# Six of eight indicator matmuls issued inside the query/key loop instead of after it

**Trace summary.** How to read it: one execution, slowest core, us unless ns; L and a number is a source line. 1 busy time by engine, 2 the same in 40 slices (tenths; PEclk the granted TensorE clock), 3 DMA queues, 4 the chain that set the end, 5 groups by cost and what they waited for, 6 DMA issues and landing times.

```text
span 3074.5 us, 58020 instructions; the slowest of 8 cores (3065.8 to 3074.5 us)
## 1 busy us (share of the span) xinstructions
PE 2646.6 (86%) x22240; PEld 2094.7 (68%) x22240; DVE 898.3 (29%) x1920; ACT 527.1 (17%) x1201; POOL 1203.7 (39%) x1059
## 2 busy tenths in 40 slices
PE   0029979998899979998799978999799988999799
PEld 0018758886688847886588856887578865888567
DVE  0012342214421352224422144122522244222530
ACT  0011231113211121112211031111211123111310
POOL 1015205660356405562155503563055612565045
PEclk9999989999999999999899998999999999999999
DMA  9970230104101140103201041011402032010500
GB/s 145 187 175 1 83 110 28 56 1 138 56 29 56 38 151 6 72 13 99 94 28 56 1 158 36 28 56 56 138 15 69 1 110 83 28 43 7 166 22 28
DMA packets 48316, 205.21 MB, mean 67 GB/s; under 512 B 6040, under 2 KB 6040, under 8 KB 42928
## 3 DMA queue, kind: packets, MB, share of 16 engines
q1 hardware_dynamic: 43920, 176.20, 17.5%
q0 software_dynamic: 4128, 25.30, 5.4%
HBM read 201.61 MB, written 25.17 MB: 74 GB/s over the span
## 4 chain that ended last, share of the span: by engine, by line
PE 79%; DVE 6%; DMA 5%; issue 3%; ACT 3%; DVEq 2%; another core or an unknown queue 1%; POOL 1%; ACTq 0%; SPq 0%; POOLq 0%
PE P L436 60%; PE P L574 4%; PE P L503 3%; PE P L614 3%; PE P L518 2%; DMA Wab<-w_attn 2%; PE P L252 2%; PE P L224 1%; DMA Wexp<-w_exp 1%; DVEq L118 1%; DMA w_attn_bf<-Wab 1%; PE P L320 1%; PE P L397 1%; POOL yecA L426 1%
## 5 line engine op out<-in xcount | busy, mean ns | idle before, releaser
L426 POOL TENSOR_TENSOR yecA<-SAA,SCA 128x512 bf16<-128x512 bf16 x512 | 595.4, 1166 | 1322.2 <-ACT SCA L401 913.6
L436 PE MATMUL P<-yecA,Wexp 128*128 128x256 bf16 x8192 | 953.3, 276 | 16.7 <-POOL yecA L426 14.9
L436 PE MATMUL P<-yecB,Wexp 128*128 128x256 bf16 x8192 | 921.1, 273 | 0.0
L436 PEld LDWEIGHTS P<-yecA,Wexp 128*128 128x128 bf16 x8192 | 793.9, 99 | 157.1 <-issue 56.7
L436 PEld LDWEIGHTS P<-yecB,Wexp 128*128 128x128 bf16 x8192 | 790.2, 98 | 118.0 <-issue 27.4
L426 POOL TENSOR_TENSOR yecB<-SAB,SCB 128x512 bf16<-128x512 bf16 x512 | 592.6, 1161 | 373.1 <-PE P L436 367.6
L454 DVE TENSOR_TENSOR XT<-XT,P 128x512 f32<-128x512 f32 x128 | 79.4, 682 | 571.7 <-PE P L436 571.7
L224 PE MATMUL P<-SAA,onescol 128*1 128x256 bf16 x192 | 25.8, 278 | 204.7 <-DVE SAA L211 204.1
L224 PEld LDWEIGHTS P<-SAA,onescol 128*1 128x1 bf16 x192 | 14.5, 84 | 214.2 <-issue 210.3
L503 PE MATMUL P<-SAB,Wab 128*128 128x256 bf16 x512 | 76.6, 299 | 49.8 <-DVE SAB L302 34.3
L244 ACT ACTIVATE yecA<-SAA 128x512 bf16<-128x512 bf16 x96 | 60.6, 631 | 283.8 <-PE P L252 184.3
(11 more groups left out here) (129 smaller groups left out, 1997.6 us busy)
## 6 DMA issues: line engine op xcount, KB each, us to landing
Wab<-w_attn_bf SPq DMA_DIRECT2D x256, 512.0 KB, 4.0
Wexp<-w_exp POOLq DMA_DIRECT2D x8, 2048.0 KB, 50.2
XT<-x_in SPq DMA_DIRECT2D x16, 1024.0 KB, 5.9
x_out<-XT SPq DMA_DIRECT2D x16, 1024.0 KB, 4.2
Wab<-w_attn POOLq DMA_DIRECT2D x16, 512.0 KB, 11.4
w_attn_bf<-Wab SPq DMA_DIRECT2D x16, 512.0 KB, 8.8
id<-c_id POOLq DMA_DIRECT2D x1, 32.0 KB, 3.0
IND<-c_ind POOLq DMA_DIRECT2D x1, 32.0 KB, 2.3
```

The source lines that it names most:

```text
L426: yd = inc("gp", lambda g, _c=c0, _e=e, _p=pp: g.tensor_mul(yec[:, _p * 2 * T:(_p + 1) * 2 * T].rearrange("p (h n) -> p h n", h=2), sa[:, ...
L436: fn = lambda tt, _e=e, _c=c, _dj=dj, _p=pp, _h=half, _bk=bank, _lo=lo: tt.matmul(_bk[:, _lo:_lo + T], Wexp[:, ((_e * NCH + _c) * D + _dj ...
```

**Old kernel.**

| what | value |
|---|---|
| time, two runs | 3222.68 us and 3077.62 us |
| profiled execution, its own time | 3076.04 us |
| its span, slowest core (core 1) | 3074.5 us |
| spans of the 8 cores | 3065.8 to 3074.5 us |
| granted TensorE clock, mean of a core | 0.970 to 0.973 |
| TensorE matmul busy | 2646.6 us (86%), 22240 matmuls |
| VectorE, ScalarE, GpSimd busy | 898.3 us (29%), 527.1 us (17%), 1203.7 us (39%) |
| expert matmuls (line 436) on the chain that ended last | 60% |
| query, key, value and output matmuls (lines 503, 518, 574, 614) on it | 3%, 2%, 4%, 3% |

**Task.**

```python
q = feature_map((x @ Wq + bq).reshape(b, s, H, HD))   # exp(-x*x/2), H=16, HD=64
k = feature_map((x @ Wk + bk).reshape(b, s, H, HD))
v = (x @ Wv + bv).reshape(b, s, H, HD)
coeff = jnp.sum(q * k, axis=-1, keepdims=True)
qkv = coeff * v
out = qkv.reshape(b, s, H * HD)
return out @ Wo + bo
```

**Change tried.** After the two chunks of each key block, from the second block on (`j2` = 1, 2, 3), the two indicator matmuls of the block before are issued, behind a wait for the last product of that block. The first of all opens the sum in B2 with `start`. Behind the wait for `qk_done[7]` only chunks 6 and 7 are left, and the last closes the sum with `stop`. The number of matmuls stays the same, and so do their operands and their order in the sum.

```diff
@@ -549,13 +549,19 @@
                 yield
             blk_free[kb] = C["pe"]
             load_for(pos[kb] + NWB)
+            if j2 >= 1:
+                wait("pe", "ve", qk_done[2 * j2 - 1])
+                for c in (2 * j2 - 2, 2 * j2 - 1):
+                    op("pe", lambda tt, _c=c: tt.matmul(
+                        B2[0:16, 0:T], IND[:, _c * 16:(_c + 1) * 16], sc[:, _c * T:(_c + 1) * T],
+                        start=(_c == 0), stop=False))
         wait("pe", "ve", qk_done[7])
         coeff_done = None
-        for c in range(NCH):
+        for c in (6, 7):
             fn = lambda tt, _c=c: tt.matmul(
                 B2[0:16, 0:T], IND[:, _c * 16:(_c + 1) * 16], sc[:, _c * T:(_c + 1) * T],
-                start=(_c == 0), stop=(_c == NCH - 1))
-            if c == NCH - 1:
+                start=False, stop=(_c == 7))
+            if c == 7:
                 coeff_done = inc("pe", fn, "pe")
             else:
                 op("pe", fn)
```

**Effect.** The changed kernel takes 3072.33 us against 3077.75 us (medians). That is 0.21%, or 6.5 us of 3077.6 us.

What follows compares the result with a forecast made beforehand. The prediction took TensorE's wait for VectorE and the indicator matmuls behind it as the path: 0.95 us gained less 0.6 us paid per phase, 5 to 6 us over 16, turns 3077 into 3071 us, range 3058 to 3084 us.

Steps and rivals of the forecast that it cites:

- Behind the loop TensorE waits for VectorE, then the eight run on the path: Behind the query/key loop: TensorE idles 1.79 or 2.19 us for the last product, then eight indicator matmuls delay the value projection.
- The gain is about 0.95 us per phase: Behind the query/key loop: six matmuls leaving give back about 0.7 us at full clock, 1.35 us at the lower.
- A pair costs about 0.4 us: Inside the query/key loop: three returning pairs cost 1.2 us per phase, half covered by ScalarE waits, 0.6 us paid.
- The new wait costs nothing: Inside the loop: the second chunk's queries already waited for ScalarE, which had waited for the same product; cost zero.
- The expert phases stay as they are: Outside the attention phases: the expert phases, 60% of the chain, were to be unchanged.
- The strongest other way: In the loop: no pair covered, delay reaching the last product; 1.2 us paid against 0.7 us saved, about 3085 us.
- The sum: Per attention phase: 0.95 us gained less 0.6 us paid leaves 0.35 us, 5 to 6 us over 16 phases.

**Why the prediction was right.**

The forecast was 3071 us and a gain of 5 to 6 us. The median was 3072.33 us, and the ratio of 0.9979 (0.9969 to 0.9990) is 6.5 us. The main cause is that six matmuls left the serial place between the last q*k product and the value projection: a kernel that drops these six and adds nothing takes 0.9968 (0.9953 to 0.9983) of the time before. Their return in the loop costs little: with the three pairs in the loop and all eight still behind it the kernel took 1.0012 (1.0001 to 1.0023). The two sum to 0.9980.

- *Behind the loop TensorE waits for VectorE, then the eight run on the path.* Right. At the full clock the value matmuls start 0.32 us after the first indicator matmul instead of 0.97 us, behind the same 1.8 us of idle time.
- *The gain is about 0.95 us per phase, because half of the gaps are followed by the lower clock, where six matmuls cost 1.35 us.* Too large. The eight ran slowed in 30 of stream A's 64 phases and in none of stream B's; and half of 0.7 and half of 1.35 us would be 1.02, not 0.95 us. Above all, what stream A saved at the lower clock it lost again: with the six left out its stretch up to the first value matmul is 0.93 us shorter, its value part 0.83 us longer. On the mean of the 16 phases the six are worth 0.51 us per phase (859.4 against 851.2 us in all), and 0.65 and 0.66 us in the shortest phases of the two streams. The low stretch did not end with the work: with the change TensorE was at the lower clock for 3.8 us of the stretch from the first query to the first output matmul of stream A instead of 2.6 us, now on the value matmuls, and the value part grew from 13.07 to 13.83 us, against 12.17 us where the clock was up all through. With 14 filler matmuls in the gap it was 12.20 us with the change and without it, so it is the gap that lets the clock fall there. By the Trainium skill, "TensorE: Matmul & The Clock Gate", section "What's actually happening", the low clock is the default state and activity releases it; the filler runs agree, with none of their 128 phases of stream A slowed there.
- *A pair costs about 0.4 us, and half of the 1.2 us for three is paid, 0.6 us per phase.* Too large. The return cost 0.10 us per phase between the kernel with the six left out and the changed one (851.2 and 852.8 us over 16 phases). In the shortest phases it is 0.22 us in stream A and at most 0.02 us in stream B. With the pairs in the loop and the full tail behind it, it was 0.36 us on the mean, and TensorE was at the lower clock for longer as well (13.9 instead of 12.8 us of stream B's first two parts). The waits cover more than was assumed: most pairs fall ahead of a wait, for ScalarE (0.35 us instead of 0.66 us), at a layer-norm step (0.30 us instead of 0.63 us) or in the gap behind the loop (1.94 us instead of 2.19 us in stream A), which becomes shorter. Two of stream B's three pairs stand right behind two layer-norm matmuls and run beside them, which nothing in the forecast had. That the place is what makes them cheap was shown by the same pairs in the output projection: that part grew by 0.84 and 0.71 us, and the return there cost 10.9 us over the 16 phases, against 1.6 us in the loop.
- *The new wait costs nothing.* Right: in the trace of the changed kernel TensorE was idle ahead of none of the 768 indicator matmuls in the loops of the 8 cores.
- *The expert phases stay as they are.* Right: the stretches between the attention phases took 1737.6 us before and 1738.4 us after.
- *The strongest other way, in which no pair is covered and the kernel takes 3085 us.* It did not come. Even with pairs in the output projection, where one of stream A's three was covered, the sum of the attention phases was 2.7 us above the kernel before (862.1 against 859.4 us), not 8.
- *The sum.* The forecast had 0.95 - 0.6 = 0.35 us per phase. The runs have 0.51 - 0.10 = 0.41 us on the mean, 6.6 us over 16 phases. By the shortest phases it would be 0.66 - 0.12 = 0.54 us, or 8.6 us; that the mean has 2 us less goes with the clock in stream A (0.06 us more per phase, instead of 0.44 us less), while stream B has 0.23 us more than its shortest phases give, for a reason that was not separated. The mechanism was right, but the closeness of the number is in part luck: both terms were too large, by 0.4 and 0.5 us against a difference of 0.35 us, and the errors cancelled.

**What to carry to other kernels.**

Before work is moved off a serial tail, look at the place it goes to: the same six matmuls cost about 0.1 us per phase in the query/key loop, mostly ahead of waits, and 0.7 to 0.8 us in the output projection, where most of them found no idle time. Here a shorter tail was worth what it takes at the full clock; the low-clock stretch behind the gap was not shortened by giving it fewer matmuls, it fell on the next ones. A gain of a few tenths of a per cent can be smaller than what the position of such stretches moves (8 us between two of these kernels in one stream), so split the trace by phase and by stream, and compare the shortest phases as well as the means. The idle time ahead of a heavy phase can be worth more than the tail: with matmuls that nobody reads in the gap behind the loop, the same in the one ahead of stream B's queries took 0.8% more off (0.9891 against 0.9972).

**What the runs showed of the hardware that was not expected.**

- Two small matmuls that write different PSUM partitions ran at the same time. The indicator matmuls write partitions 0 to 15. Behind the layer-norm matmuls of line 252, which write partition 32, they start 0.01 us after them and the whole takes no longer than line 252 alone. Behind those of line 224, which write partition 0, the pair takes its full 0.31 us (2851.84 to 2852.15). It was so for all 256 indicator matmuls behind line 252 and all 128 behind line 224. This agrees with the Trainium skill, "TensorEngine Tiling (Array Packing)", section "Key Properties", by which different tiles of the array can execute in parallel.
- A change between matmuls of 128 output rows and narrow ones costs about 0.1 us: a group of 8 takes 0.87 us up to the next group where both are wide (2846.01 to 2846.88) or both narrow (2850.97 to 2851.84), and 0.97 us from a wide to a narrow one (2844.30 to 2845.27). The same section says that a change of tiling mode drains TensorE, without a figure; that the drain is what these 0.1 us are was not tested.
- Behind the gap of about 2 us ahead of the value projection the clock was at half in most tiles of stream A: it was low behind it in 49 of 64 phases before (idle 2.19 us) and in 56 of 64 after (idle 1.94 us), and with filler matmuls in the gap in none. In stream B, with 1.79 us of idle time at the same place, none of the 64 groups of eight indicator matmuls was slowed (0.97 us each).
- With both gaps filled, the mean granted clock of a core rose from 0.97 to 0.98, and the kernel took 25 us less than with one gap filled (0.9891 against 0.9972).
